# Attention value matmuls of two query tiles issued as one group, in an audio-tower layer on one core

**Profile.** One profiled execution on the slowest core, in us unless ns is written; L12 is line 12 of the kernel. 1 busy time (PEld: TensorE's weight loads), 2 busy tenths in 40 slices (PEclk: granted clock), 3 DMA queues, 4 the chain that ended last, 5 costly groups with the idle time before them and its releaser, 6 DMA issues.

```text
span 1641.4 us, 39159 instructions
## 1 busy us (share of the span) xinstructions
PE 1489.7 (91%) x10468; PEld 859.4 (52%) x10468; DVE 1401.3 (85%) x3402; ACT 1363.4 (83%) x2693; POOL 1196.1 (73%) x2062
## 2 busy tenths in 40 slices
PE   3699999999999999999999999999996888988986
PEld 1345555555555555555555555555542666666664
DVE  5878998888888888888888888988863899999996
ACT  2368898888888888888888888888886788888886
POOL 3556777777777777777777777777645788889885
PEclk9999999999999999999999999999997999999998
DMA  4433334333433343333333333333320011111111
GB/s 143 139 107 101 94 108 110 91 105 105 113 94 92 105 112 91 105 105 105 103 91 105 98 106 91 109 101 111 88 77 1 20 37 31 35 37 31 34 37 39
DMA packets 115155, 139.70 MB, mean 85 GB/s; under 512 B 8586, under 2 KB 101479, under 8 KB 114596
## 3 DMA queue, kind: packets, MB, share of 16 engines
q1 hardware_dynamic: 113508, 134.43, 29.2%
q10 hardware_dynamic: 1600, 4.72, 0.8%
HBM read 68.81 MB, written 70.31 MB: 85 GB/s over the span
## 4 chain that ended last, share of the span: by engine, by line
PE 50%; POOL 20%; issue 11%; DVE 8%; ACT 3%; POOLq 2%; DMA 1%; DVEq 0%; SPq 0%; ACTq 0%
PE maxima_ps L442 13%; PE heads_ps L475 11%; PE scores_ps L459 10%; PE work_ps L373 5%; PE scores_ps L1263 4%; POOL qkv_tokens L1509 3%; DVE maxima L694 3%; POOL probs L1459 2%; PE work_ps L392 2%; PE work_ps L382 2%; POOL h_centred L1004 2%; DVE resid L746 2%; PE work_ps L1281 2%; POOL shift_rest L966 1%; POOL channels L1477 1%
## 5 line engine op out<-in xcount | busy, mean ns | idle before, releaser
L694 DVE TENSOR_REDUCE maxima<-maxima_ps 125x1 f32<-125x375 f32 x1536 | 798.7, 542 | 93.8 <-PE maxima_ps L442 80.0
L531 ACT ACTIVATE probs<-scores_ps 125x750 f32<-125x750 f32 x768 | 592.8, 796 | 94.6 <-PE scores_ps L459 90.9
L442 PE MATMUL maxima_ps<-stacks 96*125 96x375 bf16 x1536 | 537.6, 356 | 32.3 <-DVE maxima L694 24.2
L442 PEld LDWEIGHTS maxima_ps<-stacks 96*125 96x125 bf16 x1536 | 206.2, 136 | 375.1 <-DVE maxima L694 235.2
L459 PE MATMUL scores_ps<-stacks 99*125 99x375 bf16 x1536 | 376.3, 326 | 5.0 <-ACT probs L531 3.1
L475 PE MATMUL heads_ps<-probs,values 125*32 125x375 f32 x3072 | 323.4, 493 | 0.8 <-ACT probs L531 0.8
L459 PEld LDWEIGHTS scores_ps<-stacks 99*125 99x125 bf16 x1536 | 208.4, 138 | 43.8 <-ACT probs L531 9.8
L1391 DVE SCALAR_TENSOR_TENSOR stacks<-scores_ps,f_gate_up_scale,probs 125x512 f32<-125x512 f32 x192 | 136.1, 747 | 12.0 <-ACT probs L1325 10.3
L1325 ACT ACTIVATE probs<-scores_ps,f_gate_up_scale 125x512 f32<-125x512 f32 x192 | 131.4, 685 | 13.7 <-PE scores_ps L1263 9.9
L1459 POOL TENSOR_SCALAR probs<-stacks,f_product_small 125x1024 f32<-125x1024 f32 x96 | 107.1, 1116 | 20.6 <-DVE f_product_small L1408 12.5
L1399 DVE TENSOR_REDUCE f_product_amax<-stacks 125x1 f32<-125x1024 f32 x96 | 116.2, 1211 | 2.3
(11 more groups left out here) (129 smaller groups left out, 2707.2 us busy)
## 6 DMA issues: line engine op xcount, KB each, us to landing
stacks<-q_scratch SPq DMA_DIRECT2D x64, 562.5 KB, 4.6
q_scratch<-parts SPq DMA_DIRECT2D x64, 281.2 KB, 3.0
stacks<-k_scratch SPq DMA_DIRECT2D x64, 281.2 KB, 5.2
q_scratch<-parts SPq DMA_DIRECT2D x64, 187.5 KB, 3.6
out<-qkv_tokens SPq DMA_DIRECT2D x32, 375.0 KB
k_scratch<-parts SPq DMA_DIRECT2D x32, 281.2 KB, 3.1
x_sb<-x SPq DMA_DIRECT2D x32, 187.5 KB, 4.6
k_scratch<-parts SPq DMA_DIRECT2D x32, 187.5 KB, 3.6
```

What stands on the lines that cost most here:

```text
L442: nc.tensor.matmul(maxima_ps[0:P, u % 2, 0:T], q_stack[parity][0:ROWS, head, tile_cols(t)], k_stack[parity][0:ROWS, head // 2, :], start=T ...
L531: nc.scalar.activation(probs[:, n % TILES, 2 * k:2 * k + 2, :], scores_ps[0:P, k, :, 0:T], ACT.Exp, scale=float(D) ** -0.5).then_inc(probs ...
L694: nc.vector.tensor_reduce(maxima[:, t, head:head + 1], maxima_ps[0:P, u % 2, 0:T], axis=AX.X, op=ALU.max)\
```

**Timings so far.**

| | us |
|---|---|
| median of three runs | 1639.75 (1639.65 to 1640.73) |
| profiled execution, its own time | 1643.22 |
| its span | 1641.4 |
| TensorE matmuls busy | 1489.7 (91%) |
| VectorE busy | 1401.3 (85%) |
| ScalarE busy | 1363.4 (83%) |
| GpSimd busy | 1196.1 (73%) |

**Reference program.**

```python
sim = jnp.einsum('bghnd,bhsd->bghns', q, k) / scale
attn = jax.nn.softmax(sim, axis=-1)
out = jnp.einsum('bghns,bhsd->bghnd', attn, v)
```

**Modification.** The value matmuls of a quad's first tile are still issued alone, one step after its scores. Those of the second tile are no longer issued at the step after its scores; they are issued one step later, directly ahead of those of the third tile, so that eight matmuls stand together. Each quad has two groups in place of three, each item eight in place of twelve. The last quad's joint group falls in step 0 of the next pass. Each step with index 2, 5, 8 or 11 has no value matmuls.

```diff
                     if live(it, MAXIMA):
                         score_for_maximum(n, 2, m, 1 - parity)
-                    if n > 0 and live(it, SCORES):
+                    if n % TILES == 1 and live(it, SCORES):
+                        weigh_values(n - 1, s, parity)
+                    if n > 0 and n % TILES == 0 and live(it, SCORES):
+                        weigh_values(n - 2, s, parity)
                         weigh_values(n - 1, s, parity)
                     if n == 0 and live(it, OUTPUT):
+                        weigh_values(STEPS - 2, it + OUTPUT, 1 - parity)
                         weigh_values(STEPS - 1, it + OUTPUT, 1 - parity)
                     if live(it, MAXIMA):
                         score_for_maximum(n, 3, m, 1 - parity)
```

**Predicted.** The prediction saw TensorE run almost without a gap in the attention stage, VectorE close behind. It summed 20 (joining) + 10 (GpSimd wait) - 20 (light steps) = 10 us gained, 1630 us, between 1602 and 1660.

**Effect.** The kernel now needs 2.5% more time.

The changed kernel takes 1680.67 us (median; 1677.24 to 1682.36) against 1639.73 us: a ratio of 1.0246, 95% interval 1.0228 to 1.0263. It is slower by 41 us.

What follows compares the result with a forecast made beforehand.

Steps and rivals of the forecast that it cites:

- The saving of a joined group: Attention stage, TensorE: a second tile in the same value group saves 0.16 us, 128 times in the run, 20 us.
- The wait for GpSimd: Longer group of step 0 delays TensorE's arrival at a transpose waiting 0.78 us an item; 10 of 25 us gained.
- The charge for the steps without a group: Every third step, about 2.2 us on TensorE: VectorE's lag costs 0.16 us a light step, 20 us back.
- extras: VectorE's work in a step without a group beside its 2.17 us of maxima, put at 0.4 to 1.3 us.
- The rival that the prediction named: Light steps keep their old length, long steps grow: 128 x 0.35 = 45 us less 20, about 1665 us; slower 0.34.
- the 0.70 us of the second tile: Cost on TensorE of adding a second tile to a value group, two passes of 0.35 us each.

**Why the prediction was wrong.**

**The main cause.** The value group of every step had filled a time in which TensorE would have waited for VectorE. The change took it out of every third step and so laid the wait bare: those steps lost 0.86 us of matmuls and became shorter by 0.10 to 0.29 us, 0.83 us for the four of an item. The steps that got the second tile grew by 0.68, 0.77, 0.79 and, in one case, 0.13 us, 2.36 us together. With 0.25 us won in the steps around them the item takes 1.28 us more; 32 items are the 41 us. Of the 0.79 us 0.17 are the clock's: in three of 27 items the granted TensorE clock fell from 2.4 to 1.2 GHz for 3.4 us within that step, which cost 4.7 us in all. The trace of the kernel before shows no such fall in this stage, and the prediction did not count one.

**The saving of a joined group: right, a little larger.** The forecast was 0.16 us for each pair of groups. The trace shows 0.23 us: 1.40 us for sixteen matmuls in a group against 0.77 us for eight, and 0.86 us for a group of its own with what it costs at both edges. The Trainium skill, TensorEngine Tiling (Array Packing), section Key Properties, says that a change of the tiling mode drains the engine. The trace agrees in so far as entry and exit of a 32-column group together cost those 0.23 us; that the drain is their reason, no run here shows. The saving is real on TensorE and did not reach the end, since TensorE did not set the pace in the steps that were to become short.

**The wait for GpSimd: right in direction and size.** The forecast counted 10 us for the long step 0, which delays TensorE's arrival at a transpose that waited for GpSimd. That wait fell from 18.0 to 10.6 us over 850 us, 0.3 us an item, 10 us in all. It is one of two reasons why step 0 grew by 0.13 us only: another 0.23 us came off a wait for VectorE earlier in this step, while TensorE now has one at the end of step 11. With the change made for the last quad alone, whose joint group stands in step 0, the kernel took 1640.94 us, the same as before; with the change made for the other three quads alone it took 1680.15 us, practically the whole loss. A long step was cheap here only where it pushed into a wait that was there anyhow.

**The charge for the steps without a group: wrong, and this decides.** The forecast charged 0.16 us for each, on the ground that VectorE, through the two maxima buffers, may lag by about 1 us and catch up in the long step. The traces show 0.57 to 0.76 us (0.86 less 0.10 to 0.29): on average 0.65 us, 128 times, 83 us where 20 were charged. The forecast's own figures gave VectorE 2.17 us and 0.4 to 1.3 us of extras in such a step, 2.6 to 3.5 us, and the sum didn't use them: the steps took 2.48 to 3.03 us, of which VectorE was busy for 2.47 to 2.96 us, and not the 2.2 us of TensorE with a small charge. Two things were missed.

First, VectorE was already the pace of two of these steps, which averages hid: in the kernel before it was idle for 0.09 and 0.16 us in steps 2 and 8, for 0.28 and 0.34 us in steps 5 and 11. In the changed kernel it is idle in these four for 0.07, 0.06, 0.17 and 0.01 us, and for 0.59, 0.96 and 0.67 us in the long steps 3, 6 and 9 (0.50 in the last without the three items with the fallen clock), where little waits for it. Catching up there gives little back, as the long step is TensorE's own. With the row maxima of the four steps shortened (345 ns for 543) the changed kernel took 1658.07 us, 23 us less, of which the kernel before shows 6 us under the same edit; with those of the long steps shortened it took 1673.64 us, 7 us less. So VectorE's work counts by the step in which it stands. The gap between the two kernels fell from 41 to 22 us with the short maxima in these four steps; up to about 5 us of this may be the clock's, which did not fall in the attention stage of that trace.

Second, in steps 2 and 5 it is also the order of a round trip, and not the amount alone. TensorE fills the single work bank (the PSUM bank that the slots share), VectorE drains it, and behind the drain reduces the third maximum; only then are the work bank and the maxima bank free for the next step. With short maxima step 2 still took 3.00 us for 3.03 and the wait for the drained bank doubled, from 5.7 to 11.4 us over 850 us. With all maxima cut to 93 columns, and the next step's first slot moved behind its first scores, VectorE stood idle for 0.47 us ahead of that drain, and TensorE still waited 0.66 us for the trip; the kernel before with the same two edits has no idle time of TensorE in these two steps.

**The rival that the prediction named** had VectorE or ScalarE hold the steps without a group at their old length while the long ones grow by 0.70 us with half of it won back, 1665 us. Its first half came close, for VectorE: the four steps kept all but 0.10 to 0.29 us of their length. With the exponentials of these steps shortened from 794 to 478 ns the kernel took 1679.43 us, no change, so ScalarE is not it. Its sum took the 20 us of the saving off once more, though the 0.70 us of the second tile already held it; 45 us without that give 1685 us, near the 1680.67 measured. That half of the 0.70 us would be lost (0.35 us for each joined pair of groups) was a guess that came out near the mark: the long steps grew by 0.59 us on average, the steps without a group gave 0.21 us back and the other steps 0.06, which leaves 0.32 us.

**What stays open.** How the remaining loss of steps 2 and 5 divides between the drained bank and the maxima bank was not settled: with short maxima in the four steps and the next slot moved behind the first scores, the kernel took 1683.56 us in place of 1658.07; steps 2 and 3 grew by 0.69 us together, as TensorE then waited for the maxima bank in step 2 and two slots met at the one work bank in step 3. What makes the clock fall in some items is open too. Nor did a run show the joined group as a gain: with all maxima at 93 columns and this later slot the changed kernel took 1660.59 us and the kernel before 1631.27 us, but the changed one also waited 12.4 us more, of 850, for the DMA that brings the operands of the maxima.

**What to carry to other kernels.**

Work on the busiest engine that stands between a request to another engine and its answer is a filler: before moving it, take the round trip that it covers (drain, reduction and bank in the order of the other engine) and not only its own length. Take the partner engine's idle time step by step; where it is near zero (0.09 us of 3.2 here), a step can't become shorter, and a step made longer can't give the time back. Joining groups to save their edges can pay where the lengthened step runs into a wait that exists anyway; here that made it free, not a gain.

**What was not expected of the hardware.**

A second tile of fp32 value matmuls, on the same four 32-column parts of the array, adds 0.63 us to a group: 0.23 us less than a group of its own between full-array matmuls. The reduction over 93 columns took 250 ns, over 187 345 ns and over 375 542 ns, so a quarter of the columns still costs nearly half of the time.
